# Stacking the high and low part of one rest block in the last stage of a two-layer convolution kernel

## The edit

In half of the groups (j of 0, 3, 4, 7 of each octet) the rest is one block of 16 rows, and half of a quarter's 32 rows were zero in the weights. These four now form one set of rests (`SETS[0]`), the groups with two blocks the other. For the first set the weights have the block twice, and the input side is a new ring `stack`, which holds the block's high part in 16 rows and its low part in the other 16; so two passes of matmuls (high weights and stack, low weights and stack) stand where three stood. (The second pass now also multiplies low weights with the low part.) To make the stack, 8 DMAs a unit copy the blocks into a buffer `blocks`, each to its own and to the neighbouring 16 rows; GpSimd copies that buffer, rounded, into the ring; VectorE does two operations, ring times `low` (0 or -1) plus block. Evictions and mains follow the new order. ScalarE makes all three high parts of a unit ahead of its first eviction, and VectorE all three low parts.

```diff
-ORDER = (0, 2, 4, 6, 1, 3, 5, 7)
-PAIRS_WRAPPED = ((2, 4), (3, 5))
+ORDER = (0, 3, 4, 7, 1, 2, 5, 6)
+SETS = (ORDER[:4], ORDER[4:])
+PAIRS_WRAPPED = ((3, 4), (2, 5))
...
+        stack = sb("d_stack", [P, stack_rows, ROWP], F32R)
+        blocks = sb("d_blocks", [P, 2, COLS], F32)
...
-            return banks[(j % 2 == o) * 4 + j // 2][:, 0:COLS]
+            return banks[(j in SETS[1]) * 4 + j // 2][:, 0:COLS]
...
+        def blocks_at(u):
+            return h[:, HB - 2:HB, :] if u == 1 else blocks
+
+        def copy_blocks(engine, u):
+            if u >= 2:
+                engine.wait_ge(stack_done, u)
+            for q, j in sorted(enumerate(SETS[0]), key=lambda of: (of[0] + 1) % 2):
+                t, block = (q + 1) % 2, (j + group_blocks(j)[1][0]) % OCT
+                engine.wait_ge(hi_done, 3 * u + t + 2)
+                src = slice(block * GC, block * GC + GC)
+                for to in (block, block ^ 1):
+                    engine.dma_start(blocks_at(u)[to * GC:to * GC + GC, :, :], x_win[src, u % 2, t:t + 2, :])\
+                        .then_inc(block_in[u % 2], 16)
...
@@ sync
+            copy_blocks(sync, 0)
+            sync.wait_ge(block_in[0], 128)
             load_window(2)
...
+            sync.wait_ge(block_in[1], 128)
             load_window(3)
...
+                if step + 2 < STEPS:
+                    copy_blocks(sync, step + 2)
                 if step + 4 < STEPS:
+                    sync.wait_ge(block_in[step % 2], 128 * (step // 2 + 2))
                     load_window(step + 4)
@@ gpsimd
                 pool.wait_ge(hi_done, 3 * u + 3)
+                if u >= 1:
+                    pool.wait_ge(copy_done, u)
                 mix(v_hi, u, 4 * u)
                 pool.wait_ge(lo_done, 3 * u + 3)
                 mix(v_lo, u, 4 * u + 2)
+                pool.wait_ge(mix_done, 4 * u + 4)
+                pool.wait_ge(block_in[u % 2], 128 * (u // 2 + 1))
+                nc.gpsimd.tensor_copy(two_rows_of_tiles(stack, 0, 2, place(u)[1]), as_rows_of_tiles(blocks_at(u)))\
+                    .then_inc(copy_done, 1)
@@ scalar
+            copy_blocks(act, 1)
...
-                    for t in range(2):
+                    for t in range(WT):
                         relu_and_hi(step + 2, t)
                 evict(step, 0)
                 evict(step, 2)
-                if ahead:
-                    relu_and_hi(step + 2, 2)
@@ vector
+            def stack_low(u):
+                dve.wait_ge(copy_done, u + 1)
+                for o in range(2):
+                    at = two_rows(stack, o, place(u)[1], NB)
+                    ins = nc.vector.scalar_tensor_tensor(at, at.bitcast(F32), pv("low"), as_rows(blocks_at(u)[:, o, :]),
+                                                         op0=ALU.mult, op1=ALU.add)
+                ins.then_inc(stack_done, 1)
...
                 if ahead:
-                    lo(step + 2, 0)
+                    for t in range(WT):
+                        lo(step + 2, t)
                 evict(step, 1)
-                if ahead:
-                    lo(step + 2, 1)
                 evict(step, 3)
...
-                if ahead:
-                    lo(step + 2, 2)
...
                         window_sum(step + 3, t)
+                if ahead:
+                    stack_low(step + 2)
@@ tensor
-            def rest_products(step, o, odd):
+            def rest_products(step, o, two):
...
+                steps = ((w_hi, v_hi), (w_lo, v_hi), (w_hi, v_lo)) if two else ((w_hi, stack), (w_lo, stack))
+                for n, (w, side) in enumerate(steps):
+                    for q, j in enumerate(SETS[two]):
...
@@ first_rests
-                rest_products(step, 0, 0)
+                rest_products(step, 0, 1)
                 if step >= 1:
                     pe.wait_ge(comb_done, 4 * step)
-                rest_products(step, 0, 1)
+                pe.wait_ge(stack_done, min(step + 2, STEPS))
+                rest_products(step, 0, 0)
```

More of the change, by code:

```diff
@@ L86 @@
 for _name, _n in (("b1", MT), ("g1", MT), ("be1", MT), ("b2", MT), ("g2", MT), ("be2", MT),
-                  ("b3", KT), ("g3", KT), ("be3", KT), ("rs", 1), ("hid_b", GROUPS), ("out_b", KT)):
+                  ("b3", KT), ("g3", KT), ("be3", KT), ("rs", 1), ("hid_b", GROUPS), ("out_b", KT), ("low", 1)):
     PARAMS[_name] = (_at, _at + _n)
@@ L805, in layer1 @@
         v_hi, v_lo = v[:, 0, :, :], v[:, 1, :, :]
+        stack_rows = 2 * (RING + 1) + 1
+        stack = sb("d_stack", [P, stack_rows, ROWP], F32R)
+        blocks = sb("d_blocks", [P, 2, COLS], F32)
+        block_in = [sem(f"d_block_in{s}") for s in range(2)]
+        copy_done, stack_done = sem("d_copy_done"), sem("d_stack_done")
         x_win, y_win, h = early.x_win, early.y_win, early.h
@@ L835, in group_at, with hid @@
             return step // CHUNKS * WPP + pos // OCT * OCT + ORDER[pos % OCT]
-        def hid(o, j):
-            return banks[(j % 2 == o) * 4 + j // 2][:, 0:COLS]
+        def hid(j):
+            return banks[(j in SETS[1]) * 4 + j // 2][:, 0:COLS]
         def acc(o, half):
@@ L850, in wait_sums, with as_rows_of_tiles @@
             engine.wait_ge(second_done, 4 * step + 2 * o + half + 1)
+        def as_rows_of_tiles(a):
+            return a.rearrange("p t (r n) -> p t r n", r=2)
+        def blocks_at(u):
[10 more added lines that the diff above has]
+                        .then_inc(block_in[u % 2], 16)
         def as_rows(a):
@@ L956, in _ @@
         def _(pool):
-            for ring in (v_hi, v_lo):
-                nc.gpsimd.memset(ring[:, 0:v_rows:RING + 1, NB:NB + ROW].bitcast(F32), 0.0).then_inc(zeros_done, 1)
+            for ring, rows in ((v_hi, v_rows), (v_lo, v_rows), (stack, stack_rows)):
+                nc.gpsimd.memset(ring[:, 0:rows:RING + 1, NB:NB + ROW].bitcast(F32), 0.0).then_inc(zeros_done, 1)
                 nc.gpsimd.memset(ring[:, :, 0:NB].bitcast(F32), 0.0).then_inc(zeros_done, 1)
@@ L969, in mix @@
                                           two_rows_of_tiles(ring[half], tile, 2, r)).then_inc(mix_done, 1)
-            pool.wait_ge(zeros_done, 6)
+            pool.wait_ge(zeros_done, 9)
             for u in range(STEPS):
                 pool.wait_ge(hi_done, 3 * u + 3)
+                if u >= 1:
+                    pool.wait_ge(copy_done, u)
                 mix(v_hi, u, 4 * u)
@@ L1004, in evict @@
                 k = group_at(step, pos)
-                nc.scalar.activation(h[:, n % HB, cols], hid(pos // OCT, k % OCT)[:, cols], ACT.Relu,
+                nc.scalar.activation(h[:, n % HB, cols], hid(k % OCT)[:, cols], ACT.Relu,
                                      bias=pv("hid_b")[:, k:k + 1]).then_inc(h_act, 1)
@@ L1078, in _ @@
                 window_sum(2, t)
+            for u in range(2):
+                stack_low(u)
             def evict(step, pos):
@@ L1083, in evict @@
                 k = group_at(step, pos)
-                nc.vector.tensor_scalar(h[:, n % HB, :], hid(pos // OCT, k % OCT), pv("hid_b")[:, k:k + 1], 0.0,
+                nc.vector.tensor_scalar(h[:, n % HB, :], hid(k % OCT), pv("hid_b")[:, k:k + 1], 0.0,
                                         ALU.add, ALU.max).then_inc(h_dve, 1)
@@ L1118, in _ @@
             upper, lower = slice(0, P // 2), slice(P // 2, P)
-            def rest_products(step, o, odd):
+            def rest_products(step, o, two):
                 p, r, _ = place(step)
-                for n, (w, side) in enumerate(((w_hi, v_hi), (w_lo, v_hi), (w_hi, v_lo))):
-                    for q in range(4):
-                        j, tile = 2 * q + odd, o + (q + 1) % 2
+                steps = ((w_hi, v_hi), (w_lo, v_hi), (w_hi, v_lo)) if two else ((w_hi, stack), (w_lo, stack))
+                for n, (w, side) in enumerate(steps):
+                    for q, j in enumerate(SETS[two]):
+                        tile = o + (q + 1) % 2
                         dr, dc = SHIFTS[shift_of(p * WPP + o * OCT + j, 2 * p + tile == KT)]
                         rows = slice(q * QUARTER, (q + 1) * QUARTER)
[L1128 to L1131, removed]
+                        ins = nc.tensor.matmul(hid(j), w[p % 2][rows, WPP + 2 * o + two, :],
+                                               two_rows(side[rows], tile if two else o, r + dr, NB + NB * dc),
+                                               start=o == 0 and n == 0, stop=o == 1 and n == len(steps) - 1)
+                        if o == 1 and n == len(steps) - 1:
                             ins.then_inc(first_done, 1)
@@ L1138, in main_products @@
                 for n, (w, side) in enumerate(((w_hi, v_hi), (w_lo, v_hi), (w_hi, v_lo))):
-                    ins = nc.tensor.matmul(hid(o, j), w[p % 2][:, o * OCT + j, :],
+                    ins = nc.tensor.matmul(hid(j), w[p % 2][:, o * OCT + j, :],
                                            two_rows(side, tile, r + dr, NB + NB * dc),
@@ L1151, in half_products @@
                         dr, dc = SHIFTS[shift_of(p * WPP + OCT + j, tile == 2)]
```

(38 more changed lines are left out.)

## The program it belongs to

```python
# layer 0: 1x1, 3x3, 1x1 convolutions with batch norm, residual, relu
out = relu(bn(conv(x, w1, b1)));  out = relu(bn(conv(out, w2, b2, pad=1)));  out = bn(conv(out, w3, b3))
x = relu(x + softplus(residual_scale)[0] * out)            # x: 64 x 1024 x 14 x 14, float32
# layer 1: 64 groups of 16 channels
padded = pad(x, 1)
per_g = concat([x] + [the 8 neighbours of x by (row, column)], axis=1).reshape(b, 64, 9 * 16, 14, 14)
hdn = relu(einsum('bmchw,mdc->bmdhw', per_g, w1) + b1)     # w1: 64 x 128 x 144
dx = einsum('bmdhw,mcd->bmchw', hdn, w2) + b2              # w2: 64 x 16 x 128
return x + dx.reshape(x.shape)
```

## Where the time went without the edit

| | |
|---|---|
| median of 3 runs | 2851.61 us (2847.46 to 2857.13) |
| the profiled execution | 2858.56 us, span 2856.8 us |
| TensorE busy | 2798.6 us (98%) |
| VectorE, ScalarE, GpSimd busy | 1945.6, 1480.4, 641.0 us |
| DMA | 425.22 MB, mean 149 GB/s |
| last stage's rest products, with the high weights (L1128) | 3584 matmuls, mean 402 ns |

### Profiler output for the unedited kernel

The page is one execution under the profiler, slowest core; times in us unless marked ns, Lnnn a source line. Parts: engine busy times, 40 slices in busy tenths (PEclk is TensorE's granted clock), DMA queues, the critical chain, the costliest instruction groups (busy, mean ns, idle before and its releaser), DMA issues.

```text
span 2856.8 us, 57421 instructions
## 1 busy us (share of the span) xinstructions
PE 2798.6 (98%) x22960; PEld 2333.8 (82%) x22960; DVE 1945.6 (68%) x2920; ACT 1480.4 (52%) x2452; POOL 641.0 (22%) x577
## 2 busy tenths in 40 slices
PE   8999799999899979999999999999999999999999
PEld 8999799999799967787877878778787787777777
DVE  5554543333555678887777877778887777777775
ACT  4443322221566655656555565555655656555554
POOL 0000432331000032232222322223222232222221
PEclk9999999999999989999999999999999999999999
DMA  6553100000356565555555545545555555555552
GB/s 230 191 186 128 34 1 1 1 0 1 133 190 219 198 207 184 168 179 166 171 176 183 183 165 170 177 164 191 177 171 176 166 182 164 168 178 162 168 176 72
DMA packets 250487, 425.22 MB, mean 149 GB/s; under 512 B 17160, under 2 KB 247560, under 8 KB 250120
## 3 DMA queue, kind: packets, MB, share of 16 engines
q1 hardware_dynamic: 250248, 421.93, 44.4%
HBM read 319.09 MB, written 102.78 MB: 148 GB/s over the span
## 4 chain that ended last, share of the span: by engine, by line
PE 63%; DMA 0%; SPq 0%; issue 0%; DVE 0%; DVEq 0%
PE d_bank L1139 36%; PE d_bank L1211 13%; PE d_bank L1128 12%; PE d_bank L1152 3%; DMA coef_spill<-coef 0%; DMA y<-y_spill 0%; SPq L931 0%; SPq L901 0%; SPq L913 0%; DVE y L1084 0%; SPq L882 0%; DVE d_res L1067 0%; SPq L925 0%; SPq L892 0%; DVEq L798 0%
## 5 line engine op out<-in xcount | busy, mean ns | idle before, releaser
L1139 PE MATMUL d_bank<-d_v,d_w_hi 128*128 128x448 f32 x3360 | 988.5, 370 | 0.9 <-POOL d_v L968 0.8
L1005 ACT ACTIVATE y<-d_bank,par 128x448 f32<-128x448 f32 (+1 forms) x1008 | 560.0, 591 | 523.0 <-PE d_bank L1128 272.8
L1084 DVE TENSOR_SCALAR y<-d_bank,par 128x448 f32<-128x448 f32 x896 | 580.7, 679 | 347.9 <-PE d_bank L1139 211.9
L968 POOL CAST d_v<-d_v 64x896 fp32r<-64x896 f32 x448 | 503.3, 1123 | 1293.8 <-ACT y L989 1263.7
L1139 PEld LDWEIGHTS d_bank<-d_v,d_w_hi 128*128 128x128 f32 x3360 | 631.8, 188 | 90.0 <-issue 34.9
L1139 PE MATMUL d_bank<-d_v,d_w_lo 128*128 128x448 f32 x1680 | 616.1, 367 | 0.0
L1211 PE MATMUL d_bank<-y,d_w_out 128*32 128x224 f32 x7168 | 364.5, 355 | 3.1 <-issue 0.9
L1128 PE MATMUL d_bank<-d_v,d_w_hi 32*128 32x448 f32 x3584 | 332.8, 402 | 16.1 <-DVE d_v L1046 16.1
L1139 PEld LDWEIGHTS d_bank<-d_v,d_w_lo 128*128 128x128 f32 x1680 | 316.1, 188 | 24.8
L1211 PEld LDWEIGHTS d_bank<-y,d_w_out 128*32 128x32 f32 x7168 | 210.6, 109 | 151.5 <-ACT y L1005 70.2
L1039 DVE SCALAR_TENSOR_TENSOR y<-y,coef 128x448 f32<-128x448 f32 x336 | 291.8, 895 | 8.4 <-DMA y<-y_spill 8.4
(11 more groups left out here) (111 smaller groups left out, 3250.4 us busy)
## 6 DMA issues: line engine op xcount, KB each, us to landing
y<-x_dram SPq DMA_DIRECT2D x84, 672.0 KB, 5.1
y<-y_spill SPq DMA_DIRECT2D x84, 672.0 KB, 6.4
y_spill<-c_y SPq DMA_DIRECT2D x28, 1792.0 KB, 6.3
d_x_res<-xr_dram SPq DMA_DIRECT2D x112, 448.0 KB, 6.1
out_dram<-d_res SPq DMA_DIRECT2D x224, 224.0 KB, 2.0
a_x<-x_dram SPq DMA_DIRECT2D x26, 1792.0 KB, 7.0
d_y_res<-y_spill SPq DMA_DIRECT2D x112, 112.0 KB
y<-x_dram SPq DMA_DIRECT2D x28, 448.0 KB, 3.7
```

The source lines that it names most:

```text
L968: nc.gpsimd.tensor_copy(two_rows_of_tiles(ring[half], WT, 2, r), two_rows_of_tiles(ring[half], tile, 2, r)).then_inc(mix_done, 1)
L1005: nc.scalar.activation(h[:, n % HB, cols], hid(pos // OCT, k % OCT)[:, cols], ACT.Relu, bias=pv("hid_b")[:, k:k + 1]).then_inc(h_act, 1)
L1084: nc.vector.tensor_scalar(h[:, n % HB, :], hid(pos // OCT, k % OCT), pv("hid_b")[:, k:k + 1], 0.0, ALU.add, ALU.max).then_inc(h_dve, 1)
L1139: ins = nc.tensor.matmul(hid(o, j), w[p % 2][:, o * OCT + j, :], two_rows(side, tile, r + dr, NB + NB * dc), start=o == 1 and n == 0, stop ...
```

## On the chip

The edit cost 11.8% of the run time.

The kernel takes 3187.42 us (median of 4 runs, 3182.72 to 3191.02) against 2852.32 us before (4 runs of it too, one more than in the table above). The ratio is 1.1181, with a 95% interval of 1.1164 to 1.1199. The prediction was 2821 us, range 2801 to 2850.

A forecast was written before the change was run, and what follows sets the result against it. The prediction took TensorE to bound the last stage, busy 1698.0 of 1700.0 us. From 2851.6 it took 46 us saved, added 7 for steps that also split weights and 8 for the start: 2821 us, range 2801 to 2850.

The forecast's parts named there:

- the finish of GpSimd's work: In each last-stage step, making all parts first lets GpSimd start over 3 us earlier and be done near 1818.
- the stacking ahead of the next late evictions: On VectorE in each step, stacking ends at 21.5, ahead of the next evictions at 22.2, a room of 0.7 us.
- The strongest way to the slower side: Additions stay at 1.0 us, VectorE's chain between combinations lasts about 16.5 us, kernel about 2885 us; slower overall 0.11.
- The additions on VectorE: Late additions in each step run at about 0.7 us instead of 1.0 once GpSimd starts earlier.
- TensorE's saving: In the rests' products, two of four runs lose one pass each: 0.41 us a step, 46 us over 112 steps.
- The stage's start: At the last stage's start TensorE waits for blocks, copy, window sums and stacking, an estimated 8 us.

## Review

### Why the prediction was wrong

**The main cause: block copies that arrive late, in a loop that had no price.** The added block copies stand in SyncE's order behind two stores and five loads of the step, and VectorE's stacking, which waits for them, stands ahead of four evictions that TensorE needs. In the kernel after, TensorE waits 234.9 us for these evictions, in 109 waits. With the copies moved to the front of that order, and nothing else changed, these waits are 4.8 us and the kernel took 2840.4 us instead of 3187.4, so this place costs 347 us, more than the whole loss of 335. With the copies left late and the stacking moved behind the four evictions it took 2962.9 us: 224 us come back when the evictions no longer wait for the copies.

What of the things ahead of the copies makes them late is shown in part. With only one 448 KB load moved from ahead of the copies to behind them the kernel took 2954.9 us. That load's issue is 0.46 us, and with it behind, the last copy landed 2.2 us after the start of its issue instead of 3.6 (medians). The other 115 us, down to 2840.4, belong to the two stores, with their wait for the combinations, and to the four other loads; they were not tried apart. With the copies in four DMAs instead of eight, the same bytes in pieces twice as large (the rows for the low part then hold a wrong block), it took 3182.1 us: a shorter issue alone gains nothing. The Trainium skill ("DMA: Bandwidth & Descriptors", section "Queues, rings and completion order") says that the descriptors of one issuing engine are consumed in ring order on each DMA engine; the run with the moved load agrees, with 232 us for one place in the order.

**The step of the prediction that failed** is the finish of GpSimd's work: it was to be done near 1818, some 11.6 us after the step's first late eviction (1806.40), and the stacking ahead of the next late evictions. That took the blocks as there when GpSimd was free. In the kernel after it was done at 2020.26, 20.1 us after such an eviction (2000.19): GpSimd was free at 2011.35 (2009.42 + 1.93), and waited 7.98 us for the blocks until 2019.32; its copy takes only 0.94 us. So the stacking, which was to end 0.7 us ahead of the next late evictions, ended at 2021.57, 3.1 us after ScalarE had begun them (2018.51). The prediction named the DMA queues as a place where work is added, and then had no term for them.

**The strongest way to the slower side was another one.** It took VectorE as full, with additions of 1.0 us, for 2885 us. VectorE was less busy than before (261 of 400 us, against 318.6), because it waited.

**The additions on VectorE: right in direction, with a price that was a mean.** They were to take about 0.7 us once GpSimd starts earlier, in place of 1.0. In the kernel after two take 1.27 us, and the same in the kernel before with only the order changed; that kernel took 2852.3 us, unchanged, as TensorE has no use for it. The prediction read 0.97 us as the price of an addition beside GpSimd. It is the mean of two: of the pair at 1819.44 in the kernel before, the first, beside a copy of GpSimd, took 1.35 us, and the second, after GpSimd's last copy, 0.67. The Trainium skill ("SBUF — State Buffer", section "Who interferes with whom") says that a VectorE instruction with two SBUF inputs contends with a GpSimd instruction that reads SBUF. The traces agree: these additions take 0.75 to 1.35 us beside GpSimd's copies and 0.67 us away from them.

**TensorE's saving: right in mechanism, and hidden.** The forecast was two passes of 0.205 us a step, 0.41 us, 46 us in all. The rests of the first set run as two passes, from 2017.70 to 2018.22, where there were three. With the copies first, 70 of the 111 steps are 0.34 to 0.41 us shorter than the same steps before, so the saving is there. The others save less or are longer, by up to 1.15 us, and all 111 together save 23 us (1782.9 against 1806.0).

**The stage's start: too small.** The estimate was 8 us. In the kernel after TensorE waits 16.7 us once for the first stack, a wait that the kernel before does not have. So even well placed the change is worth 2852 - 46 + 17 = 2823 us before any wait in the steps, and 2840 was measured with the copies first. The 17 us between lie in the steps that save less. VectorE waits 104.4 us there for the loads of input windows (8.4 us before), 14.7 of them once at the stage's start, and the window's 672 KB loads from `y_spill` take 9.8 us from issue to landing in the median instead of 6.4. In one step such a wait of 2.07 us puts an eviction late and TensorE stands idle for 0.43 us. This is the likeliest source, and was not tried.

**The clock adds to the loss, in half of the steps.** In a step of the kernel after, TensorE stood idle for 1.87 us before its second products, and the granted clock fell to its lower level (0.50, which is 1.2 GHz of 2.4) for the stretch that follows:

```profile
1536.00:1538.00 2.00, 0.20 (x4) 0.20 (x8) 2.00 (x4) 2.00 (x5) 0.00 (x0) 0.96 0.91 283
1538.00:1540.00 2.00, 2.00 (x24) 1.06 (x20) 2.00 (x5) 2.00 (x5) 0.00 (x0) 0.50 1.00 386
```

These are the windows of that kernel (columns as in the table by stretch: busy time of TensorE, its weight loads, VectorE, ScalarE, GpSimd, granted clock, DMA share, GB/s). There 48 products took 4.16 us, where they took 2.83 in a step without the fall. They lie in the loop, and so that step lasted longer, 19.5 us from one set of second products to the next (1534.96 to 1554.50). It was no exception: in 59 of the 111 steps these products took 3.6 us or more, at a granted clock of at most 0.69 in the mean, and in the other 52 the clock was 1.00. The 59 last 20.1 us in the mean and the others 18.1, and the products alone are 72 us longer. With the one load moved behind the copies the idle time of TensorE is shorter, and only 2 steps have slow products. The windows of the last stage, first of the kernel after and then with the load moved:

```profile
1060.00:3100.00 2040.00, 1801.53 (x16375) 1360.31 (x16374) 1384.39 (x2347) 1019.39 (x1800) 507.12 (x530) 0.95 0.58 170
1060.00:2800.00 1740.00, 1644.85 (x15614) 1261.64 (x15617) 1397.04 (x2243) 972.81 (x1719) 528.25 (x506) 1.00 0.65 191
```

So of the 232 us that the place of this load costs, some 70 came back with the clock (57 steps, about 1.2 us each), and the rest with the shorter loop. Where TensorE hardly stands idle, the clock does not fall: with the copies first no step has slow products.

### What to carry to other kernels

Where a change adds a DMA, find its place in the issuing queue and add up what is queued ahead of it, in waits, issues and bytes: a load that is needed next step does not belong ahead of a copy that is needed in this one. Then look at what stands behind the consumer in its engine's order; an operation that waits for a DMA, put ahead of evictions that TensorE needs, turns a late transfer into idle time of TensorE in every step. Follow such additions round the whole step once, as a loop, and compare the length of the loop with the step. Where the loop leaves TensorE idle in each step, look at the granted clock too: here it made a loss of idle time larger.

### What the runs showed of the hardware that was not expected

Halving the number of copies at the same bytes, in pieces twice as large, changed nothing (3182.1 against 3187.4 us), though it took 2.5 us of issue out of each step. One load of 448 KB in front of 8 copies of 56 KB moved the kernel by 232 us. And idle times of TensorE of 1.9 to 3.5 us in a step came with the lower granted clock just behind them in 59 steps, while behind idle times of 1.1 to 2.5 us in 50 others the same products ran in 2.83 us; the two ranges overlap, and what decides between them was not tried.
